# Four graph-attention layers in one kernel: the place of the row sums and the share of scores by VectorE in the first layer

## The edit

The matmuls of the row sums leave `add` for a function of their own, `add_counts`, with the same body; it is called in each step behind `mask` of the step, where `add` was called ahead of it. In the last stripe of the first layer `by_relu` gave VectorE the scores of three steps in four; now that stripe follows the rule at the end of the function, three steps in eight by VectorE. The other stripes keep their choice.

```diff
         if L == LAYERS - 1 and s == NS - 1:
             return u < 2
-        if L == 0 and s == NS - 1:
-            return u % 4 == 0
-        if L == 0 and u >= TS // 2:
+        if L == 0 and s < NS - 1 and u >= TS // 2:
             return u % 2 == 0
...
                                      stop=False, skip_group_check=True)
                 last.then_inc(pv_done, 1)
+
+            def add_counts(k):
+                L, S, jb = k // KT, k // TS, k % TS
                 if L == 0 and k % 2 == 1:
                     for p in range(2):
                         for h in range(2):
...
                             mask(k + LEAD)
                         if fresh:
                             add(k)
+                        add_counts(k)
                         if S > 0 and u in TURN_AT:
```

## The program it belongs to

```python
scores = (Wh @ a1)[:, None] + (We @ a2)[None, :]
e = jnp.where(scores > 0, scores, ALPHA * scores)
e = jnp.where(adj > 0, e, NEG_BIG)
attention = jax.nn.softmax(e, axis=1)
h_prime = attention @ entity_embs + item_embs
x = _layernorm(x + jax.nn.elu(h_prime))
```

## Baseline

| what | before |
|---|---|
| median of 3 runs | 3495.17 us (3494.76 to 3496.1) |
| profiled execution, its own time | 3494.83 us |
| its span | 3493.0 us |
| TensorE matmul busy | 3272.3 us (94%) |
| VectorE busy | 3118.4 us (89%) |
| ScalarE busy | 2969.7 us (85%) |
| mean granted clock of TensorE | 0.988 |

### Profiler output for the unedited kernel

The page is one execution under the profiler, slowest core; times in us unless marked ns, Lnnn a source line. Parts: engine busy times, 40 slices in busy tenths (PEclk is TensorE's granted clock), DMA queues, the critical chain, the costliest instruction groups (busy, mean ns, idle before and its releaser), DMA issues.

```text
span 3493.0 us, 86458 instructions
## 1 busy us (share of the span) xinstructions
PE 3272.3 (94%) x36772; PEld 1453.8 (42%) x36772; DVE 3118.4 (89%) x4924; ACT 2969.7 (85%) x2990; POOL 410.1 (12%) x414
## 2 busy tenths in 40 slices
PE   3899999999999898999999999899999999998998
PEld 2333333333333333444444443334444444444776
DVE  6989898898987999999999997999999999978887
ACT  1898778787887668999999999898999999987876
POOL 2001010010110431000000002510000000000233
PEclk8899999999999999999999999999999999999999
DMA  9998787787873111112112221111222222223763
GB/s 146 134 206 127 116 122 119 111 121 115 123 116 98 50 62 62 69 68 77 71 72 74 74 74 71 63 63 62 74 74 74 74 74 74 74 74 110 262 256 97
DMA packets 118083, 347.46 MB, mean 99 GB/s; under 512 B 15296, under 2 KB 84928, under 8 KB 84928
## 3 DMA queue, kind: packets, MB, share of 16 engines
q0 software_dynamic: 67584, 67.12, 21.0%
q1 hardware_dynamic: 45984, 270.62, 20.9%
q10 hardware_dynamic: 4128, 4.19, 0.6%
HBM read 474.02 MB, written 69.21 MB: 156 GB/s over the span
## 4 chain that ended last, share of the span: by engine, by line
PE 41%; issue 21%; ACT 19%; DVE 16%; POOL 2%; SPq 0%; DMA 0%; DVEq 0%; ACTq 0%; POOLq 0%
PE banks L1234 15%; ACT prob L633 14%; PE banks L1221 9%; DVE scrap L796 7%; PE banks L1242 5%; PE banks L1329 5%; ACT banks L622 4%; DVE banks L876 4%; PE banks L1209 3%; POOL e_small L529 1%; ACT rows L545 1%; PE banks L1155 1%; PE banks L1196 1%; DVE adj_f L1033 0%; PE banks L1117 0%
## 5 line engine op out<-in xcount | busy, mean ns | idle before, releaser
L796 DVE CUSTOM_DVE_ANT_0 scrap<-t_row,ring 128x1024 int8<-128x1024 f32 x1536 | 1824.0, 1226 | 12.1 <-ACT t_row L637 3.9
L1234 PE MATMUL banks<-prob,h_mem 128*64 128x512 f32 x6144 | 1625.8, 609 | 48.3 <-ACT prob L633 26.3
L633 ACT ACTIVATE prob<-banks,at_col 128x1024 f32<-128x1024 f32 x912 | 1014.2, 1112 | 156.5 <-PE banks L1221 151.2
L1221 PEld LDWEIGHTS banks<-big_diag,ring 128*64 128x64 fp8e4 x24576 | 762.8, 110 | 714.6 <-issue 446.3
L1221 PE MATMUL banks<-big_diag,ring 128*64 128x128 bf16 x24576 | 974.6, 222 | 73.3 <-DVE banks L876 72.7
L876 DVE SCALAR_TENSOR_TENSOR banks<-rows,nb_col 128x1024 f32<-128x1024 f32 x624 | 806.7, 1297 | 263.6 <-ACT prob L633 207.1
L622 ACT ACTIVATE banks<-rows,tb_col 128x1024 f32<-128x1024 f32 x912 | 1019.5, 1118 | 9.7
L633 ACT ACTIVATE prob<-banks,t_col 128x1024 f32<-128x1024 f32 x624 | 692.1, 1109 | 87.4 <-PE banks L1221 87.0
L1209 PEld LDWEIGHTS banks<-rows_sb,sel 3*128 3x128 bf16 x1824 | 85.5, 91 | 748.0 <-ACT banks L622 518.8
L1234 PEld LDWEIGHTS banks<-prob,h_mem 128*64 128x64 f32 x6144 | 308.0, 136 | 186.0 <-ACT prob L633 128.3
L1209 PE MATMUL banks<-rows_sb,sel 3*128 3x512 bf16 x1824 | 355.1, 386 | 5.3 <-ACT banks L622 4.2
(11 more groups left out here) (176 smaller groups left out, 986.2 us busy)
## 6 DMA issues: line engine op xcount, KB each, us to landing
ring<-mask_bytes SPq DMA_DIRECT2D x192, 1024.0 KB, 4.8
ring<-in_adj POOLq DMA_DIRECT2D x128, 512.0 KB, 12.4
mask_bytes<-ring SPq DMA_DIRECT2D x64, 1024.0 KB, 4.6
out_x<-x_cur SPq DMA_DIRECT2D x8, 256.0 KB, 3.7
prob<-in_L_gnn_a SPq DMA_DIRECT2D x6, 0.2 KB, 6.7
prob<-in_L_gnn_W SPq DMA_DIRECT2D x3, 16.0 KB, 6.6
h_mem<-in_L_gnn_entity_embs ACTq DMA_DIRECT2D x1, 0.2 KB, 13.4
x_cur<-in_x ACTq DMA_DIRECT2D x1, 0.2 KB, 24.8
```

Of the source, the lines that this page charges most:

```text
L633: act.activation(prob[:, k % PROBS, :], z(k), ACT.Exp, bias=shift[:, lp, jb:jb + 1]).then_inc(exp_done, 1)
L796: dve.tensor_tensor_reduce(scrap[:, no % 2, :], t_row[:, W * c:W * c + W], chunk(g)[:, b, :], 1.0, -3.0e38, ALU.subtract, ALU.max, part_ma ...
L1221: last = pe.matmul(into[F * i:F * i + F, P * b:P * b + P], edges8(g)[:, b, at:at + F], big_diag[:, :], start=False, stop=False, skip_group ...
L1234: last = pe.matmul(banks[F * h:F * h + F, 6, :], x_aug[:, jb, :], prob[:, k % PROBS, BANK * h:BANK * h + BANK], start=fresh, stop=False, s ...
```

## On the chip

The edit cost 0.96% of the run time.

The kernel became slower: a median of 3528.24 us (3525.69 to 3533.78, 4 runs) against 3495.41 us (3494.76 to 3496.1, 4 runs) of before. The ratio is 1.0096, with a 95% interval of 1.0081 to 1.0110, so 33 us were lost where 11 us were expected to be won.

What follows compares the result with a forecast made beforehand. TensorE was taken to bound the first layer's middle stripes, VectorE its last. About 11 us saved in the last stripe, counted in full, and nothing net from the moved row sums took 3495.41 us to 3484 us, range 3470 to 3498.

Steps and rivals of the forecast that it cites:

- 11 us won in the last stripe: Last stripe of the first layer: 24 scores leave VectorE, TensorE becomes the limit at about 154 us, some 11 us saved.
- the shares: Busy shares over the last stripe's 165 us, after the change: VectorE 132, ScalarE 130, TensorE 154 us.
- The second term: Row sums moved behind the masks: gain for masks and loss for VectorE scores cancel, a few us either way.
- and so the exponentials, come about 1 us earlier in odd steps: Middle stripes: with row sums moved, masks and thus exponentials of odd steps start about 1 us sooner.
- The strongest way to the other side: Six middle stripes: TensorE stands 0.3 us at some 85 odd VectorE scores, 25 us lost, 3509 us; slower had chance 0.15.
- TensorE's idle 2%: Middle stripes: the most the moved row sums can gain, some 17 us over six stripes.

## Review

### Why the prediction was wrong

The forecast had two terms: 11 us won in the last stripe by handing 24 scores from VectorE to ScalarE, and nothing, a few us either way, for the row sums issued behind the masks. The first was right. With only the scores handed over and the row sums in their old place the kernel took 3483.9 us, 10 us less than before, and the last stripe 158.2 us instead of 169.4: VectorE had been its limit, and TensorE took over (busy for 19.30 us of 20 in a stretch of that stripe), with the gain that the shares had given. The predicted 3484 us is the time of that half of the change.

The second term failed, in the sentence that the masks, "and so the exponentials, come about 1 us earlier in odd steps". The masks did, 1.38 us after the mask ahead of them instead of 2.42; the exponentials did not, 3.17 us after that same mask instead of 3.10. The main cause of the slowdown is that the exponential of an odd step may not overwrite its probability buffer before the row sums that read it are done, and the change put just those sums behind the mask of that step. Its start moved from 0.68 us after the mask's start to 1.78 us after it. That closed a loop of row sums, exponential, VectorE score and mask of 4.28 us per pair of steps, where the pair had taken 4.17 us at TensorE's pace; where VectorE had other work inside the loop it cost more: one pair in each middle stripe took 4.82 us instead of 4.17, and 4.20 with the wait taken out. With the row sums moved but reading a constant, so that nothing waits for them, the kernel took 3503.8 us instead of 3528.2: 24.5 us of the 44.4 us that the move cost on top of the new scores (3528.2 against 3483.9). The same substitution with the sums in their old place changed nothing (3493.1 us beside 3493.9).

The wait is written in the code that the change does not touch: the exponential waits for `den_done`. The forecast looked at what the move gave the mask and what it took from the score, and not at the third party that waits for the moved matmuls.

The strongest way to the other side, which the forecast named, was real and smaller than the cause it missed: masks that stand for a VectorE score because the row sums no longer fill that time. It was priced at 25 us; putting the sums back ahead of just those masks, with the buffer wait out of the way, gave 10.4 us (3503.8 to 3493.3). The price was too high because it let TensorE stand 0.3 us at each of some 85 odd VectorE scores; the rule that chooses the scores gives 24 such in a middle stripe, 144 in six, so the count was off as well. In the second half of the stripes, with the buffer wait gone, an even pair took 4.20 us (row sums at 928.69 and 932.89 us), against 4.17 before; the stall gathers at three masks of a stripe, where VectorE has other work in front of the score, most at that of step 59, where TensorE stood 1.75 us instead of 1.05.

The remaining 9.5 us are read from traces; no run takes them all back. A part lies in the first stripe, where no score is VectorE's and a pair takes 4.64 us instead of 4.49, with or without the wait. Another part, about 4.5 us in the six middle stripes, lies at the ends of stripes: the pair of steps across an end takes 5.38 us instead of 4.36 wherever the row sums come behind the mask there. With those sums alone put ahead again, and the buffer wait out of the way, the pair took 4.36 us and the six stripes 875.6 us instead of 879.8, though the kernel's median fell by 2.2 us only. These shares hold for the order in which the causes were taken out; they were not tried in another.

TensorE's idle 2% bounds what a reordering can win, and so the forecast used it; it bounds no loss. TensorE was shown busy for 155.1 us of 160 after the change as well, with 5% fewer matmuls done.

### What to carry to other kernels

Before moving an operation, list everyone who waits for its completion, above all the engine that will overwrite what it reads: here a second reader of a triple buffer decided when the next exponential could start. Then look at what the operation was hiding in its old place; work ahead of a wait hides at most as much of it as the work lasts (here row sums of 1.07 us shortened one stand of TensorE by 0.7 us). Where an engine seems full before and after, count finished instructions per stretch instead of busy time.

### What the runs showed of the hardware

The order of the matmuls on TensorE had a price here, beside any wait. In the first stripe the product (weights of 128x64) began 0.47 us after the mask (also 128x64), the row sums (128x32) 0.57 us after it, and the pair of steps grew from 4.49 to 4.64 us with the same matmuls. In the kernel with the row sums behind the masks and reading a constant a mask also began sooner after a product of its own shape, 0.86 us (927.28 to 928.14 us), than row sums did after a product in the kernel before, 0.95 us (928.50 to 929.45 us). In the first stripe the old order changes the shape of the weights five times in a pair, the new one six times; where VectorE makes the odd score it is four times in both, and there the new order, with no wait for the row sums, cost 4.20 us against 4.17. The Trainium skill's page "TensorEngine Tiling (Array Packing)", section "Key Properties", says that changing the tiling mode, not just the tile, drains the engine. The traces fit that, with about 0.15 us a pair for the one more change in the first stripe; no run here tried the shapes by themselves, so that they are the reason is not shown.
